# Attention over a long context on 8 cores: half-bank score steps, a fourth first-pass bank, and fewer, longer visits to the column-tiled matmuls

## The chip, the cores and the metric

The kernel runs on the 8 NeuronCores of one Trainium2 chip. Each core computes a quarter of the 1024 query rows of one of two batches (256 rows) and needs no other core's result. The metric is the device time of the slowest core, in microseconds. TensorE does matmuls (the profile shows weight loads apart, as PEld), ScalarE is ACT, VectorE is DVE, GpSimd is POOL, and SP issues nearly all DMA transfers. Matmul results go to PSUM, which has eight banks of 512 fp32 columns for 128 partitions.

## What is computed

```python
x = x + _L0_xattn_ref(_layernorm(x), ctx, ...)        # attention with one head over 2048 context rows
x = x + _L0_ffn_ref(_layernorm(x), ...)               # low-rank experts with a gate
x = x + _L1_xattn_ref(_layernorm(x), ctx, ctx, mask, ...)
#   16 heads of 32: q, k, v = split(x @ Wq + bq), split(ctx @ Wk + bk), split(ctx @ Wv + bv)
#   attn = softmax(q k^T / sqrt(32) + mask * -1e9);  out = concat(attn v) @ Wo + bo
x = x + _L1_ffn_ref(_layernorm(x), ...)               # 512 -> 128 -> 2048, gelu, 2048 -> 128 -> 512
```

## The kernel before, in words

Three stages follow one another on every engine. The first (to about 199 us) does block one and the keys, values and queries of the second attention. The second, `second_stage` (L1029 to L1365), is the attention with 16 heads, and the only one that the change alters. The third does the output projection (L1473) and the last feed-forward block.

The second stage works on four quads of four heads. Queries are 256 per head and core, keys 2048, in 16 key blocks of 128. Each quad has two passes over its scores.

- **First pass.** Per head, two query tiles of 128 by four chunks of 512 keys: 32 score tiles a quad. TensorE makes one (`score_tile`, L1102, queries as weights, 114 rows) into a PSUM bank of the ring `FIRST = (0, 1, 4)`, and DVE reads its row maximum (L1238). After the last tile of a quad DVE forms the shifts (`shift_of`), TensorE turns them (`turn_shift`, L1267), and DVE writes them as extra rows of the quad's queries (`move_shift`, L1193). Only then may the quad's second pass start. Quad 0's first pass has been done in the first stage (`early`), so that here there are 96 tiles, for quads 1 to 3, which run beside the second pass of the quad before.
- **Second pass.** 64 steps g (quad u = g // 16, key block kt = g % 16). `second(g)` makes the scores of four heads the other way round, keys on the partitions: four matmuls 128 keys by 256 queries (L1296) into a pair of banks, `SECOND[g % 2]` and the next, (2, 3) or (5, 6). It first waits for the exponential of step g - 2. ACT takes the exponential of both banks in one instruction (L1159, 128x1024) into one of `P_SLOTS = 4` buffers `exps`.
- **Values and sums.** `values(g)` (L1308) multiplies the exponentials with the values, in full fp32, as four column-tiled matmuls of 32 output columns, one for each head, which accumulate in the left half of bank 7 over the quad. The denominators are column sums: POOL adds the buffers of two steps (`pair_sum`, L1137, for the first 24 pairs), and `add_up` (L1315) multiplies the sum with ones, column-tiled too, into the right half of bank 7. In the last quad DVE adds pairs (L1199), then pairs of pairs (L1203), and the sums go to bank 4 (`sum_last`).
- **End of a quad.** ACT moves bank 7 out (`move_both`, L1151), DVE takes the reciprocals of the sums in four chunks (L1213), POOL scales (L1143), ACT adds the bias (L1167).

The order on TensorE is written out by hand. It goes by 32 periods of two steps. `first_pass_order` (L1009) places the tiles in three places of a period: two, two and one in the fullest (`QUAD1_SLOTS`, `LATER_SLOTS`), and the turn of quad u behind step 14 of the quad before.

```python
for p in range(PERIODS):
    second(2 * p)
    for x in beside[p][0]: first(x)
    second(2 * p + 1)
    for x in beside[p][1]: first(x)
    if p > 0: visit(p - 1)          # values(2p-2), values(2p-1) and a sum: column-tiled
    for x in beside[p][2]: first(x)
last_visit()
```

DVE follows the same order for its reads (L1248 to L1258), with the four reciprocals of the quad before in one period. ACT and POOL follow the steps. SP loads the keys of heads 10 to 15 into the slots of used heads when a quad's second pass is through (`load_head`, L1066).

## Time and profile before

| | |
|---|---|
| median of 3 runs | 341.91 us (341.56 to 342.31) |
| the profiled execution, its own time | 342.0 us |
| its span on the slowest core (core 1) | 340.2 us |
| spans of the eight cores | 338.8 to 340.2 us |
| granted TensorE clock | 1.0 on all cores, 2.4 GHz |
| second stage in the span | 199.9 to 309.0 us |

The page gives the busy time of each engine and the costliest groups of instructions. Fp32 matmuls of the column-tiled kind have two records each. A timeline merges equal instructions that follow each other and shows in square brackets how long the engine sat idle before them and what ended it. Matmuls overlap in the pipeline, so the spacing of their starts tells their cost and the shown duration does not.

### The profile page before, as it was taken

To read this page: it belongs to the slowest core of one execution; us is meant where nothing else is said; L and a number is where in the kernel's file an instruction comes from. 1 tells how busy PE (TensorE), PEld (TensorE's weight loads), DVE (VectorE), ACT (ScalarE), POOL (GpSimd) and SP (SyncE) were. 2 spreads that over 40 slices of the span, in tenths; PEclk is the share of its full clock that TensorE was granted. 3 is DMA by queue.
4 is the path that set the end of the run, shared out by engine and by line. 5 is a ranking of instruction groups with operands and counts; after the bars stand their busy time and mean duration, and the time that the engine had idled before them with its cause. 6 is when DMAs were issued, how large, how long until landed. Compare 5 with 4: busy or idle time off the path is not lost.

```text
span 340.2 us, 6286 instructions; the slowest of 8 cores (338.8 to 340.2 us)
## 1 busy us (share of the span) xinstructions
PE 325.6 (96%) x2373; PEld 256.0 (75%) x2373; DVE 221.3 (65%) x380; ACT 149.1 (44%) x234; POOL 115.2 (34%) x97
## 2 busy tenths in 40 slices
PE   1999999999999999999999999999999999999896
PEld 1798989898899987777888766667667666664795
DVE  5483855588737862644558898888877983885411
ACT  1373514304926451141311134566556555982463
POOL 5020301000760266560300007667657658200400
PEclk9999999999999999999999999999999999999999
DMA  6999999495999299850836119109505960000001
GB/s 171 312 313 297 107 218 346 106 212 143 122 251 220 101 189 215 201 106 0 176 94 144 54 52 191 31 18 228 131 0 142 308 204 0 2 2 0 4 15 49
DMA packets 24046, 46.56 MB, mean 137 GB/s; under 512 B 4778, under 2 KB 7850, under 8 KB 22332
## 3 DMA queue, kind: packets, MB, share of 16 engines
q1 hardware_dynamic: 23724, 46.14, 57.0%
q8 instruction: 20, 0.33, 0.4%
q14 instruction: 10, 0.08, 0.1%
q10 hardware_dynamic: 292, 0.01, 0.1%
HBM read 34.03 MB, written 8.93 MB: 126 GB/s over the span
## 4 chain that ended last, share of the span: by engine, by line
PE 88%; DVE 5%; POOL 2%; issue 1%; DMA 1%; ACT 1%; SPq 0%; DVEq 0%; POOLq 0%
PE ps L165 21%; PE ps L917 12%; PE ps L1102 9%; PE ps L1308 8%; PE ps L1296 8%; PE ps L877 7%; PE ps L951 7%; PE ps L1315 3%; DVE part_max L1238 3%; PE ps L894 3%; PE ps L1509 2%; PE ps L1503 2%; PE ps L1473 2%; PE ps L849 1%; DMA xs<-in_x 1%
## 5 line engine op out<-in xcount | busy, mean ns | idle before, releaser
L1159 ACT ACTIVATE exps<-ps 128x1024 f32<-128x1024 f32 x64 | 62.5, 1024 | 40.4 <-PE ps L1296 40.4
L1137 POOL TENSOR_TENSOR pair_sum<-exps,exps 128x1024 f32<-128x1024 f32 x24 | 57.3, 2386 | 65.3 <-ACT exps L1159 65.3
L1238 DVE TENSOR_REDUCE part_max<-ps 128x1 f32<-128x512 f32 x96 | 61.2, 680 | 12.6 <-PE ps L1102 12.2
L1102 PE MATMUL ps<-k_aug,q_aug 114*128 114x512 f32 x128 | 48.2, 430 | 1.8 <-DVE part_max L1238 0.9
L917 PE MATMUL ps<-w_kv,ctxT 128*128 128x512 f32 x192 | 48.5, 396 | 0.0
L165 PE MATMUL ps<-ctxT,w_kv 128*128 128x512 f32 x192 | 45.0, 391 | 0.0
L917 PEld LDWEIGHTS ps<-w_kv,ctxT 128*128 128x128 f32 x192 | 35.8, 188 | 8.5 <-issue 0.5
L1296 PEld LDWEIGHTS ps<-q_aug,k_aug 114*128 114x128 f32 x256 | 36.9, 188 | 6.8 <-issue 2.5
L165 PEld LDWEIGHTS ps<-ctxT,w_kv 128*128 128x128 f32 x192 | 35.6, 188 | 7.3
L1296 PE MATMUL ps<-q_aug,k_aug 114*128 114x256 f32 x256 | 40.2, 286 | 0.0
L1102 PEld LDWEIGHTS ps<-k_aug,q_aug 114*128 114x128 f32 x128 | 23.0, 188 | 16.0 <-DVE part_max L1238 12.2
L1308 PE MATMUL ps<-exps,v_sb 128*32 128x256 f32 x512 | 34.4, 385 | 0.0
L588 ACT ACTIVATE v_sb<-ps 128x512 f32<-128x512 f32 x16 | 9.5, 596 | 48.1 <-PE ps L917 48.1
L585 ACT ACTIVATE k_part<-ps,bk 128x512 fp32r<-128x512 f32 x16 | 10.9, 686 | 31.5 <-PE ps L165 28.7
L165 PEld LDWEIGHTS ps<-folded,ctxT 128*128 128x128 f32 x192 | 23.4, 189 | 0.2
L165 PE MATMUL ps<-folded,ctxT 128*128 128x258 f32 x192 | 23.5, 282 | 0.0
L785 DVE TENSOR_REDUCE early_max<-ps 128x1 f32<-128x1024 f32 x16 | 19.5, 1224 | 5.2 <-PE ps L1102 5.2
L1308 PEld LDWEIGHTS ps<-exps,v_sb 128*32 128x32 f32 x512 | 13.5, 109 | 12.4 <-issue 4.9
L737 DVE SCALAR_TENSOR_TENSOR k_part<-ps,bk,k_part 128x512 fp32r<-128x512 f32 x16 | 11.8, 739 | 16.9 <-ACT k_part L585 15.6
L951 PE MATMUL ps<-exps_high,ctx_high 128*128 128x258 f32 x64 | 18.3, 285 | 0.0
L951 PE MATMUL ps<-exps_high,ctx_low 128*128 128x258 f32 x64 | 18.1, 282 | 0.0
L951 PE MATMUL ps<-exps_low,ctx_high 128*128 128x258 f32 x64 | 18.0, 282 | 0.0
(199 smaller groups left out, 488.7 us busy)
## 6 DMA issues: line engine op xcount, KB each, us to landing
k_aug<-scratch_k SPq DMA_DIRECT2D x48, 256.0 KB
scratch_k<-k_part SPq DMA_DIRECT2D x32, 256.0 KB, 8.9
stage<-in_ctxT SPq DMA_DIRECT2D x4, 1024.0 KB, 16.9
stage<-in_ctx SPq DMA_DIRECT2D x4, 1024.0 KB, 9.3
q_aug<-q_part SPq DMA_DIRECT2D x48, 32.0 KB, 1.9
k_aug<-rows SPq DMA_DIRECT2D x10, 128.0 KB
w_q_v<-in_wq0T SPq DMA_DIRECT2D x4, 256.0 KB, 7.1
w_k<-in_wk SPq DMA_DIRECT2D x1, 1024.0 KB, 10.8
```

What stands on the lines that cost most here:

```text
L165: last = nc.tensor.matmul(out, w, x, start=(k == 0), stop=(k == len(pairs) - 1))
L737: v.scalar_tensor_tensor(out=k_part[1][slot % K_SLOTS][:, :], in0=ps[:, bank(step), :], scalar=bk1[:, step[2]:step[2] + 1], in1=k_part[0][ ...
L785: v.tensor_reduce(m.early_max[:, i // 2, i % 2:i % 2 + 1], ps[:, at:at + 2, :].rearrange("p n k -> p (n k)"), AX_X, ALU.max).then_inc(dve_ ...
L877: last = mm(out, w, x, start=(k == 0), stop=(k == len(pairs) - 1))
L917: last = mm(out, w, x, start=(j == 0), stop=(j == len(pairs) - 1))
L951: last = mm(ps[:, c, 0:NT], rows[a][:, k, cols(c)], exps[b][:, k, :], start=(n + k + i == 0), stop=(n == NCH - 1 and k == CT - 1 and i == ...
L1102: return nc.tensor.matmul(out, q_aug[u][:, h, cols(t)], k_aug[(u * HPQ + h) % HEAD_SLOTS][:, n * 512:(n + 1) * 512], start=True, stop=True)
L1137: nc.gpsimd.tensor_tensor(pair_sum[j % 2][:, :, :], probs[2 * j % P_SLOTS][:, :, :], probs[(2 * j + 1) % P_SLOTS][:, :, :], ALU.add).then_ ...
L1159: nc.scalar.activation(probs[g % P_SLOTS][:, :, :].rearrange("p (a b) q -> p a (b q)", a=2), ps[:, at:at + 2, :], ACT.Exp).then_inc(exp_do ...
L1238: v.tensor_reduce(part_max[:, h * QT + t, n:n + 1], ps[:, bank, :], AX_X, ALU.max).then_inc(first_read, 1)
L1296: last = mm(ps[:, SECOND[g % 2] + h // 2, h % 2 * OWN:(h % 2 + 1) * OWN], k_aug[(u * HPQ + h) % HEAD_SLOTS][:, cols(kt)], q_aug[u][:, h, : ...
L1308: last = mm(ps[h * HD:(h + 1) * HD, BOTH, 0:OWN], v_sb[kt // CT][:, kt % CT, (u * HPQ + h) * HD:(u * HPQ + h + 1) * HD], probs[g % P_SLOTS ...
```

## The change

The second pass goes by half steps of one bank: two heads' scores (two matmuls) go into one bank and ACT takes 128 exponentials of 128x512. The score banks are a ring of three, `SECOND = (2, 3, 5)`, and half step i waits for the exponential of the last half step in its bank. From the last quad on, when the first pass is through, the ring has six banks, (2, 3, 5, 0, 1, 6). The first pass has four banks, (0, 1, 4, 6), and four instead of three tiles ahead of step 0. Steps and visits are told apart: there is a visit after steps 4, 7, 10 and 13 of a quad and after the second step of the next one, with three, three, three, three and four steps of values and one, two, one, two and two pair sums. `P_SLOTS` is 6, with the two new buffers behind `small`, where the weight `v1` was placed; that goes to another offset. Tiles of quad 1 go two (sometimes three or four) a step over steps 0 to 11, those of a later quad 32 over 16 steps. The turn stays behind step 14. The reciprocals go one each to steps 4 to 7 of a quad, ACT's move ahead of the exponential of step 2, its bias behind that of step 12.

```diff
-P_SLOTS = 4
+P_SLOTS = 6
...
+    weights = [8 * tile, 8 * tile + tile // 2, 9 * tile, 9 * tile + tile // 2, small + 2 * tile, small + 2 * tile + tile // 2]
+    m.exps = [at(f"exps{i}", offset, [P, HPQ, OWN]) for i, offset in enumerate(weights)]
...
-    m.w = {"wo1": at("wo1", small, wide), "v1": at("v1", small + 2 * tile, [P, 1, FF]),
+    m.w = {"wo1": at("wo1", small, wide), "v1": at("v1", 3 * tile, [P, 1, FF]),
...
-MOVE_AT, INVERT_AT, SCALE_AT, BIAS_AT = 0, 1, 2, 3
-LED = 3
-QUAD1_SLOTS = {p: (2, 2, 1) for p in range(6)}
-LATER_SLOTS = {-2: (0, 1, 1), -1: (1, 1, 1), 0: (1, 1, 1), 1: (1, 2, 1), 2: (2, 2, 1), 3: (2, 2, 1), 4: (2, 2, 1),
-               5: (2, 2, 1)}
-TURN_PERIOD = QP - 1
+VISITS = {4: ((0, 3), (0,)), 7: ((3, 6), (1, 2)), 10: ((6, 9), (3,)), 13: ((9, 12), (4, 5)), 17: ((12, 16), (6, 7))}
+LAST_VALUES, LAST_SUM_AT = (12, 14), {7: 0, 10: 1, 15: 2}
+MOVE_STEP, INVERT_STEP, SCALE_AT, BIAS_STEP, TURN_STEP = 2, 4, 4, 12, 14
+LED = 4
+FIRST_QUAD = ((2, 0), (2, 0), (2, 0), (2, 0), (2, 1), (2, 0), (2, 0), (2, 1), (2, 0), (2, 0), (2, 2), (2, 0))
+EACH_QUAD = ((1, 0), (2, 1), (2, 0), (1, 0), (2, 0), (2, 1), (2, 0), (1, 0), (2, 1), (2, 0), (1, 0), (2, 1), (2, 0), (1, 0),
+             (2, 1), (2, 0))
+FIRST_TILES_STEP = 12
...
+def visit_after(g):
+    u, step = divmod(g, KT)
+    if g == STEPS - 1:
+        return u, LAST_VALUES, ()
+    if step + KT in VISITS and u > 0:
+        u, step = u - 1, step + KT
+    return (u, *VISITS.get(step, ((0, 0), ())))
...
-    FIRST, SECOND, BOTH, LAST_SUM = (0, 1, 4), (2, 5), 7, 4
+    FIRST, SECOND, BOTH, LAST_SUM = (0, 1, 4, 6), (2, 3, 5), 7, 4
+    LAST_RING, LAST_FROM = (2, 3, 5, 0, 1, 6), 2 * (STEPS - KT)
...
+    def half_bank(i):
+        return LAST_RING[(i - LAST_FROM) % len(LAST_RING)] if i >= LAST_FROM else SECOND[i % len(SECOND)]
+    def half_bank_used(i):
+        return next((j for j in range(i - 1, -1, -1) if half_bank(j) == half_bank(i)), None)
...
-            nc.scalar.activation(probs[g % P_SLOTS][:, :, :].rearrange("p (a b) q -> p a (b q)", a=2),
-                                 ps[:, at:at + 2, :], ACT.Exp).then_inc(exp_done, 1)
+            for half in range(2):
+                act.wait_ge(second_done, 2 * g + half + 1)
+                nc.scalar.activation(probs[g % P_SLOTS][:, 2 * half:2 * half + 2, :].rearrange("p b q -> p (b q)"),
+                                     ps[:, half_bank(2 * g + half), :], ACT.Exp).then_inc(exp_done, 1)
...
+        for g in range(STEPS):
+            for x in beside[g][0]:
+                first(x)
+            if g >= KT and INVERT_STEP <= g % KT < INVERT_STEP + CHUNKS:
+                invert(g // KT - 1, g % KT - INVERT_STEP)
+            for x in beside[g][1]:
+                first(x)
+            if g % 2 == 1 and POOL_PAIRS <= g // 2 < LAST_PAIR:
+                add_pairs(g // 2)
...
+            elif g == STEPS - KT:
+                pe.wait_ge(first_read, sh.first_count)
+            for half in range(2):
+                used = half_bank_used(2 * g + half)
+                if used is not None:
+                    pe.wait_ge(exp_done, used + 1)
+                for h in (2 * half, 2 * half + 1):
+                    last = mm(ps[:, half_bank(2 * g + half), h % 2 * OWN:(h % 2 + 1) * OWN],
+                              k_aug[(u * HPQ + h) % HEAD_SLOTS][:, cols(kt)], q_aug[u][:, h, :], start=True, stop=True)
+                last.then_inc(second_done, 1)
...
+        def visit(g):
+            u, (begin, end), pairs = visit_after(g)
+            for kt in range(begin, end):
+                values(u * KT + kt)
+            if u < QUADS - 1:
+                for j in pairs:
+                    sum_pair(u * QP + j)
+            elif g % KT in LAST_SUM_AT:
+                sum_last(LAST_SUM_AT[g % KT])
...
+        for g in range(STEPS):
+            second(g)
+            for x in beside[g][0]:
+                first(x)
+            visit(g)
+            for x in beside[g][1]:
+                first(x)
         last_visit()
```

The other edits only count `second_done` and `exp_done` in half steps.

## Rows read from the trace of the kernel before

**Rows 1.** The page: busy time of each engine over the span.
```profile
PE 325.6 (96%) x2373; PEld 256.0 (75%) x2373; DVE 221.3 (65%) x380; ACT 149.1 (44%) x234; POOL 115.2 (34%) x97
```

**Rows 2.** The page: the chain that ended last, by engine.
```profile
PE 88%; DVE 5%; POOL 2%; issue 1%; DMA 1%; ACT 1%; SPq 0%; DVEq 0%; POOLq 0%
```

**Rows 3.** Groups by line and shape, 199.8 to 309 us; busy us, mean ns.
```profile
L1296 PE MATMUL ps<-q_aug,k_aug 114*128 114x256 f32 x256 | 40.2, 286 | 0.0
L1102 PE MATMUL ps<-k_aug,q_aug 114*128 114x512 f32 x96 | 37.9, 438 | 1.8 <-DVE part_max L1238 0.9 <-issue 0.6
...
L1308 PE MATMUL ps<-exps,v_sb 128*32 128x256 f32 x512 | 34.4, 385 | 0.0
L1315 PE MATMUL ps<-pair_sum,ones 128*32 128x256 f32 x224 | 17.2, 379 | 0.3 <-POOL pair_sum L1137 0.3
...
L1315 PE MATMUL ps<-exps,ones 128*32 128x256 f32 x16 | 1.0, 379 | 0.0
```

**Rows 4.** Busy time by stretch: the opening and the last quad of the second stage.
```profile
199.88:206.51 6.63, 6.42 (x28) 4.13 (x29) 6.60 (x11) 3.69 (x4) 2.39 (x1) 1.00 0.40 93
...
287.50:308.97 21.47, 21.47 (x268) 13.82 (x264) 14.50 (x15) 18.01 (x20) 3.50 (x2) 1.00 0.01 2
```

**Rows 5.** Timeline of PE, one period with one tile: start us, us.
```profile
281.45 0.50 PE L1102 MATMUL ps<-k_aug,q_aug 114*128 114x512 f32 x1
281.79 1.10 PE L1296 MATMUL ps<-q_aug,k_aug 114*128 114x256 f32 x8
282.82 1.07 PE L1308 MATMUL ps<-exps,v_sb 128*32 128x256 f32 x16
283.71 0.61 PE L1315 MATMUL ps<-pair_sum,ones 128*32 128x256 f32 x8
284.25 0.38 PE L1296 MATMUL ps<-q_aug,k_aug 114*128 114x256 f32 x1
```

**Rows 6.** Busy time by period: us, then PE, PEld, DVE, ACT, POOL.
```profile
240.73:244.58 3.85, 3.85 (x41) 2.55 (x37) 3.17 (x5) 2.36 (x3) 2.45 (x3) 1.00 0.58 128
229.49:232.76 3.27, 3.27 (x40) 2.17 (x36) 2.50 (x4) 1.94 (x2) 2.28 (x2) 1.00 1.02 238
294.50:297.08 2.58, 2.58 (x36) 1.69 (x32) 2.48 (x2) 2.23 (x3) 0.32 (x1) 1.00 0.00 0
...
234.82:239.29 4.47, 4.02 (x38) 2.56 (x37) 4.47 (x9) 2.85 (x3) 2.48 (x2) 1.00 0.98 218
```

**Rows 7.** Timelines of DVE and PE: DVE's reads, a reciprocal, a shift, a waiting tile.
```profile
200.55 6.67 DVE L1238 TENSOR_REDUCE part_max<-ps 128x1 f32<-128x512 f32 x11
...
264.93 0.54 DVE L1213 RECIPROCAL inverse<-bo 128x64 f32<-128x64 f32 x1
...
268.06 0.50 PE L1102 MATMUL ps<-k_aug,q_aug 114*128 114x512 f32 x1 [0.47 <-DVE part_max L1238]
...
285.13 1.23 DVE L1193 TENSOR_TENSOR q_aug<-ps,block 16x1024 fp32r<-16x1024 f32 x1 [1.75 <-PE ps L1267]
```

**Rows 8.** Timeline of PE: a sum that waits for POOL.
```profile
286.91 0.64 PE L1315 MATMUL ps<-pair_sum,ones 128*32 128x256 f32 x8 [0.34 <-POOL pair_sum L1137]
```

**Rows 9.** Timelines of ACT, and of PE in the last quad.
```profile
65.51 0.69 ACT L585 ACTIVATE k_part<-ps,bk 128x512 fp32r<-128x512 f32 x1 [2.03 <-PE ps L165]
66.09 2.18 ACT L546 ACTIVATE ctx_high<-stage 128x512 fp32r<-128x512 f32 x4
...
241.74 1.96 ACT L1159 ACTIVATE exps<-ps 128x1024 f32<-128x1024 f32 x2 [2.50 <-PE ps L1296]
243.60 0.50 ACT L1167 ACTIVATE o_all<-o_all,bv 128x256 f32<-128x256 f32 x1
...
290.25 0.60 ACT L1151 ACTIVATE bo<-ps 128x512 f32<-128x512 f32 x1
...
292.21 1.36 PE L1296 MATMUL ps<-q_aug,k_aug 114*128 114x256 f32 x8
...
294.50 1.22 PE L1296 MATMUL ps<-q_aug,k_aug 114*128 114x256 f32 x8
```

More of the change, by code:

```diff
@@ L1009, in first_pass_order @@
+EACH_QUAD = ((1, 0), (2, 1), (2, 0), (1, 0), (2, 0), (2, 1), (2, 0), (1, 0), (2, 1), (2, 0), (1, 0), (2, 1), (2, 0), (1, 0),
+             (2, 1), (2, 0))
+FIRST_TILES_STEP = 12
 def first_pass_order():
-    beside = [[[], [], []] for _ in range(PERIODS)]
+    beside = [[[], []] for _ in range(STEPS)]
     before = []
     for u in range(1, QUADS):
-        start = (u - 1) * QP
         tiles = [("tile", u, h, t, n) for h in range(HPQ) for t in range(QT) for n in range(NCH)]
-        slots = QUAD1_SLOTS if u == 1 else LATER_SLOTS
-        places = [(start + p, place) for p, counts in slots.items() for place, n in enumerate(counts) for _ in range(n)]
+        counts, start = (FIRST_QUAD, 0) if u == 1 else (EACH_QUAD, (u - 2) * KT + FIRST_TILES_STEP)
@@ L1020, in first_pass_order @@
         if u == 1:
             before, tiles = tiles[:LED], tiles[LED:]
-        assert len(places) >= len(tiles)
-        for tile, (p, place) in zip(tiles, places):
-            beside[p][place].append(tile)
-        beside[start + TURN_PERIOD][0].insert(0, ("turn", u))
-    return before, beside
+        places = [(start + i, place) for i, both in enumerate(counts) for place, n in enumerate(both) for _ in range(n)]
+        assert len(places) == len(tiles), (len(places), len(tiles))
+        for tile, (g, place) in zip(tiles, places):
+            beside[g][place].append(tile)
@@ L1029, in second_stage @@
+    for u in range(1, QUADS):
+        beside[(u - 1) * KT + TURN_STEP][0][0:0] = [("turn", u)]
+    return before, beside
+def visit_after(g):
[5 more added lines that the diff above has]
+    return (u, *VISITS.get(step, ((0, 0), ())))
 def second_stage(nc, d, s, sh, m, sem):
     ps = sh.ps
-    FIRST, SECOND, BOTH, LAST_SUM = (0, 1, 4), (2, 5), 7, 4
+    FIRST, SECOND, BOTH, LAST_SUM = (0, 1, 4, 6), (2, 3, 5), 7, 4
+    LAST_RING, LAST_FROM = (2, 3, 5, 0, 1, 6), 2 * (STEPS - KT)
@@ L1048, in second_stage @@
     before, beside = first_pass_order()
-    first_order = before + [x for period in beside for place in period for x in place]
+    first_order = before + [x for step in beside for place in step for x in place]
     first_at = {x: i for i, x in enumerate(first_order)}
@@ L1153, in scalar @@
         for g in range(STEPS):
-            act.wait_ge(second_done, g + 1)
+            if g % KT == MOVE_STEP and g >= KT:
+                move_both(g // KT - 1)
             if g >= P_SLOTS:
@@ L1247, in vector @@
             first(x)
-        for p in range(PERIODS):
-            inverts = list(range(CHUNKS)) if p % QP == INVERT_AT and p >= QP else []
-            for place in beside[p]:
-                for x in place:
-                    first(x)
-                    if inverts:
-                        invert(p // QP - 1, inverts.pop(0))
-            for i in inverts:
-                invert(p // QP - 1, i)
-            if POOL_PAIRS <= p < LAST_PAIR:
-                add_pairs(p)
+        for g in range(STEPS):
[7 more added lines that the diff above has]
+                add_pairs(g // 2)
         divide_last()
@@ L1289, in second @@
                 pe.wait_ge(first_read, first_at[("turn", u)] + 1)
[L1290 to L1292 removed]
+            if g == 0:
                 pe.wait_ge(shift_moved, 1)
                 pe.wait_ge(sh.act_done, ACT_AT[("v", NCH - 1, CT - 1)])
[L1295 to L1298 removed]
+            elif g == STEPS - KT:
[8 more added lines that the diff above has]
+                last.then_inc(second_done, 1)
         def values(g):
@@ L1328, in sum_last @@
             add_up(pair_sum[j % 2], LAST_SUM, 0, i == 0, False).then_inc(sums_done, 1)
-        def visit(p):
-            values(2 * p)
-            values(2 * p + 1)
-            if p < POOL_PAIRS:
-                sum_pair(p)
-            elif p > POOL_PAIRS + 1 and p % 2 == 0:
-                sum_last((p - POOL_PAIRS) // 2 - 1)
+        def visit(g):
[7 more added lines that the diff above has]
+                sum_last(LAST_SUM_AT[g % KT])
         def last_visit():
@@ L1351, in tensor @@
             first(x)
-        for p in range(PERIODS):
-            second(2 * p)
-            for x in beside[p][0]:
+        for g in range(STEPS):
+            second(g)
+            for x in beside[g][0]:
                 first(x)
-            second(2 * p + 1)
-            for x in beside[p][1]:
-                first(x)
-            if p > 0:
-                visit(p - 1)
-            for x in beside[p][2]:
+            visit(g)
+            for x in beside[g][1]:
                 first(x)
```

42 lines of the change are left out of this document (15 added, 27 removed).

## The prediction

> **What bounds the kernel now.** I read the page's busy shares first: TensorE is busy 96% of the span, its weight loads overlap that, and DVE is next with 65% [rows 1]. The chain that ended last says the same: 88% of it is PE, and DVE, POOL and ACT together are 8% [rows 2]. So time can only come from fewer or shorter TensorE pieces, or from its waits. The changed stage lasts from the first score tile at 199.88 us to the first output projection at 308.97 us [rows 4], 109.09 us. Its groups give what TensorE must do whatever the order [rows 3]: 96 first-pass tiles, 256 score matmuls (64 steps of four), 512 records of values (64 steps of eight), and 224 + 16 records of sums (30 groups of eight).
>
> The prices are in single periods. The one of 281.45 us [rows 5] holds one tile, eight score matmuls, two steps of values and one sum, and lasts 2.80 us. A period with three tiles takes 3.27 us [rows 6], so a tile is (3.27 − 2.80) / 2 = 0.235 us. Eight score matmuls take the time between 281.79 and the visit less its entry, 0.118 each, 0.47 a step. Values of two steps take 282.82 to 283.71 = 0.89, 0.43 a step; the sum takes 283.71 to 284.25 = 0.54, that is 0.43 and 0.11 more. Then 2.80 − 0.235 − 0.945 − 1.295 = **0.325 us** is what going into and out of the column-tiled matmuls costs: about 0.09 before the first values, 0.11 after the last sum, 0.1 on the first matmul that follows (0.34 instead of 0.235, 281.45 to 281.79), and the rounding. A visit pays this once, however long it is.
>
> The stage's own waits are the rest. A period with five tiles should take 2.80 + 4 × 0.235 = 3.74 and takes 3.85 [rows 6]; its fifth tile waits for a bank of three. There are ten such. The two periods that hold the four reciprocals last 4.47 us each; with five and four tiles they should take 3.74 and 3.50. In the second of them a tile waits 0.47 us for DVE [rows 7]. The opening takes 6.63 us [rows 4] for 12 tiles (2.82), four steps (1.89) and the entry (0.09), so 1.83 is waiting: DVE reads a tile every (6.67 − 0.68) / 10 = 0.60 us [rows 7], slower than TensorE makes them. At 286.91 a sum waits for POOL, with TensorE idle 0.34 [rows 8]; the last matmul before is shown 0.38 long [rows 3] and would have been followed after 0.2, so the wait is 0.34 + 0.2 = 0.54.
>
> **Part 1, fewer visits.** Before, 31 visits are entered (period 1 to 31; the last visit follows on without a switch). After, quads 1 to 3 have five each (after steps 4, 7, 10, 13 and the second step of the next quad), the last has four and the closing one: 20. The matmuls in them are the same. 11 × 0.325 = **−3.6 us**. TensorE is the chain, so this is on the path.
>
> **Part 2, four banks for the first pass.** After each visit DVE has caught up. With seven tiles in three steps the sixth tile needs the second one's read, done 0.6 us before, so the ten waits of 0.11 go (−1.1). Reciprocals now come one a step, and a stretch of four steps with nine tiles is about 8.6 us of TensorE against 9 × 0.60 + 4 × 0.45 = 7.2 of DVE (a reciprocal adds 0.4 to 0.5, as its row is 0.54 [rows 7]): −0.73 − 0.97 = −1.7. DVE stays the cover here; without it these 1.7 come back. The opening now has 14 tiles before its first visit and the last needs the tenth read, 200.55 + 6.0 + 0.05 = 206.6, so the visit starts near 207.0 where work alone gives 205.6: 1.4 of waiting instead of 1.83, −0.4. The summed waits removed here are **−3.2 us**.
>
> **Part 3, half steps.** There are 128 exponentials of 128x512 instead of 64 of 128x1024. The old ones take 1.03 us and follow each other after 0.93 (1.96 − 1.03) [rows 9]. No half one is in the trace. Its spacing is bounded below by half of 0.93 = 0.46 (nothing fixed), and above by the 0.69 of a 128x512 with a bias operand and no overlap. Nearest are the copy of the same shape out of PSUM, 0.60, less the overlap of 0.10 seen between exponentials, and the four 128x512 in 2.18, (2.18 − 0.60) / 3 = 0.53. I take 0.51. ACT then has 1.02 a step against 1.7 of TensorE in quads 1 to 3, so as an engine it is covered. But the ring has three half banks: the second half of the third step in a cycle waits for the exponential of the first half of the second. Counted from the end of a visit: tile, first half at 0.34, its exponential at 0.34 + 0.12 + 0.28 + 0.04 = 0.78, the third one at 0.78 + 2 × 0.51 = 1.80, with its own 0.60 and 0.05 for the signal ended at 2.45; with two tiles, then one, in the cycle TensorE wants that bank at 2.22. That is 0.23 of waiting, in seven cycles of quads 2 and 3: **+1.6 us**. (Cycles of two and two tiles want it at 2.45: nothing.) Steps 44 and 45 have no tiles beside them: another **+0.4**. At a spacing of 0.46 the seven cost 1.0; at 0.69, 4.8.
>
> The Trainium skill (ScalarE: Activation LUTs, section What ACT_TABLE_LOAD costs) speaks against splitting: each ACTIVATE has a fixed 186 ns, of which back-to-back ones hide 93, so by its figures a half has a spacing of 0.52 and a length of 0.61. The trace agrees for the whole ones (1.03 and 0.93). By that page the sum would be some 0.2 us higher.
>
> In the last quad the ring has six halves, three steps, and there is nothing beside: a cycle of three steps, values and a sum is 1.42 + 1.30 + 0.43 + 0.33 = 3.5 of TensorE against 3.06 of ACT. ACT's 32 halves, one move (0.60) and one bias (0.50) [rows 9] sum to 17.4 in a quad that took 21.47 [rows 4]. It is covered, and two waits for banks, seen where eight score matmuls span 1.36 instead of 1.22 [rows 9], go (−0.3).
>
> **Part 4, the turn of the shift.** It stays behind step 14, but the visit between it and step 16 is gone. It is 1.23 us on DVE, and started at 285.13 just after its transpose [rows 7]; before, the visit at 285.50 hid it. Now, from the end of the visit after step 13: tile, step 14, transpose done near 1.1; DVE, busy with the tile until 1.22, writes until 2.45. TensorE has two tiles, step 15 and one tile, and is at step 16 by 2.1: +0.45, twice. At quad 4 it has only steps 46 and 47 and arrives at 1.1, while the write ends at 2.1: +1.0. **+1.9 us**. Queued behind is everything on TensorE; ACT starves with it. Bounds: 0 if DVE takes it at once and step 15 stretches by ring waits anyway, 3.7 (three times 1.23) if all is exposed.
>
> **Part 5, pairs and queues.** POOL's 2.4 us sums are now due twice in some visits. Pair 2 can start when step 5's exponential is done, about 1.9 us into the cycle, and is due near 5.0; pair 5 of quad 3 is tight (+0.1); pairs 6 and 7, 4.8 us after a visit, are due after 5.3. So the 0.54 of POOL waiting shrinks to 0.1: −0.4. DVE has the same seven sums in the last quad, and the sum due at step 58 is ready 0.4 before it. Six buffers let exponentials run to the next visit; ACT never waits for values. SP's key loads wait for the same steps as before, and the first tile that needs such a key (the one of head 10) comes four steps later, as before. The counts of the semaphores double at no cost; the weights' new place moves no load.
>
> **Sum.** Switches, waits removed, ring, steps 44 and 45, the last quad's waits, turns, POOL: −3.6 − 3.2 + 1.6 + 0.4 − 0.3 + 1.9 − 0.4 = **−3.6 us**. The profiled execution took 342.0 us, 1.8 around its 340.2 span and 0.1 over the median 341.9. So 342.0 − 3.6 = **338.4 us**. The same prices rebuild the stage of before: 96 × 0.235 + 64 × 0.47 + 94 × 0.43 = 93.4 of work (94 groups: 64 of values, 30 of sums), 32 × 0.325 = 10.4 of switches (31 visits and the projection behind the last) and 5.5 of waits (1.83 + 1.1 + 1.7 + 0.54 + 0.3), 109.3 where 109.09 was measured.
>
> **Rivals.**
> *The new waits are larger*: the turn is fully exposed and the ring costs 0.4 a cycle; +1.8 and +1.2, less what the turn's wait gives back to ACT: about 340.8. For it: DVE is busy 3.17 of the 3.85 us of such a period [rows 6]. Against: it is idle after each visit.
> *The new waits hardly show*, because the ring's wait is absorbed where DVE or the turn would wait: 338.4 − 3.0 = 335.4. For it: I add waits of one engine one by one. Against: most lie in different cycles.
> *The change doesn't do what it says*: the 0.325 is not paid per visit but grows with the groups in it. Then the −3.6 falls out, the other terms cancel, and the time is 342.0. Against it stand the equal prices in periods of one, three and no tiles (2.58 without a tile [rows 6]).
> *Slower: ACT becomes the bound through the half exponentials.* Place: L1159, the ring's third bank and all of the last quad. At a spacing of 0.69 seven cycles wait 0.68 (4.8 instead of 1.6), two wait 0.45 (+0.9), and the last quad is 32 × 0.69 + 1.1 + 0.5 + 1.0 = 24.7 where 21.6 was planned (+3.1): 338.4 + 7.2 = 345.6. It decides from about 0.62: at 0.60 it is 341.4. For it: ACT is busy 18.0 of the last 21.47 us already. Against: 0.53 and 0.60 [rows 9].
>
> **Numbers.** A measurement of this kernel can tell 0.2%, 0.7 us. My forecast has 0.60 (336.6 to 340.0), the larger waits 0.14, the smaller 0.08, nothing 0.07, slower 0.11. Faster 0.60 + 0.14 + 0.08 = 0.82 less 0.01 of its edge, 0.81; same 0.08; slower 0.11. The range 335.6 to 341.6 takes in the larger waits and leaves out slower, most of nothing and part of the smaller ones.
>
> **What would show it.** Twenty entries to values, each 0.33 of the PE timeline; tiles no longer waiting for DVE after the opening; exponentials of 128x512 near 0.60 long; PE waiting for ACT inside the third step of cycles in quads 2 and 3, and for DVE's 1.23 ahead of steps 16, 32 and 48; a last quad near 20.5 plus the values that it inherits. I am wrong if half exponentials follow each other at over 0.6, if sums wait for POOL, or if the stage is not about 105.5 us long.

## The result, and the profile of the changed kernel

The changed kernel takes 343.57 us (343.32 to 343.87, six runs) where the kernel before, timed beside it, takes 341.81: ratio 1.005, 95% interval 1.0037 to 1.0063. It is **slower by about 1.8 us**. I had forecast 338.4, with 0.11 for slower. A second measurement on another chip gave 1.0049 (1.0034 to 1.0065). On one of the three chips used further below, most executions of every kernel, the kernel before included (360.4 us there), have a granted TensorE clock of about 0.81 from 20 to 160 us but of 1.0 in the second stage, so kernels are compared by their ratio to the kernel before on the same chip and by the length of the second stage.

The page of the changed kernel: busy time by engine, and the chain that ended last.

```profile
PE 325.7 (95%) x2373; PEld 258.9 (76%) x2373; DVE 223.5 (65%) x380; ACT 152.1 (45%) x298; POOL 115.2 (34%) x97
...
PE 85%; DVE 8%; ACT 2%; issue 2%; DMA 1%; POOL 1%; DVEq 0%; ACTq 0%
```

TensorE's work is the same as in [rows 1], but its part of the chain has fallen from 88 to 85%, DVE's has risen from 5 to 8 and ACT's from 1 to 2 [rows 2]. The time is in waits.

Groups of the changed kernel's second stage by line: busy us, mean ns, then the idle time ahead and who ended it.

```profile
L1191 ACT ACTIVATE exps<-ps 128x512 f32<-128x512 f32 x128 | 66.0, 611 | 33.9 <-PE ps L1327 33.3
...
L1327 PEld LDWEIGHTS ps<-q_aug,k_aug 114*128 114x128 f32 x256 | 37.9, 188 | 10.5 <-ACT exps L1191 3.9 <-DVE q_aug L1222 2.2 <-issue 1.2
...
L1132 PEld LDWEIGHTS ps<-k_aug,q_aug 114*128 114x128 f32 x96 | 17.0, 188 | 9.0 <-issue 5.1 <-DVE part_max L1267 3.3
```

Against the kernel before, the score matmuls' weight loads wait longer (10.5 instead of 6.8 us), those of the tiles less (9.0 instead of 14.4), and a half exponential is 0.611 us long.

To say where the time went I summed, over the second stage, the distance from each matmul's start to the next one's and took off what the kind costs undisturbed (tile 0.235, score 0.118, a group of four column-tiled records, two of which make a step's values or one sum, 0.216, transpose 0.03). The work so counted is 93.47 us in both kernels. The stage runs from the first tile to the first projection matmul:

```
us                                       before    changed   difference
stage                                    109.10    110.62      +1.52
entering and leaving visits (31, 20)       9.42      6.06      -3.36
opening, before the first visit            1.73      1.38      -0.35
tiles that wait for DVE                    2.62      0.80      -1.82
inside steps: banks and late weight loads  0.49      5.23      +4.74
ahead of steps 16, 32, 48 (the turn)       0.00      1.87      +1.87
sums that wait for POOL or DVE             0.53      1.43      +0.90
rest                                       0.84      0.38      -0.46
```

The three lines below the stage's are the gain that the change was good for, 5.5 us. The next three took 7.5 back. Of the 1.76 us of the whole time the stage has 1.52.

I call the steps from one visit to the next a cycle, and count quads from 1 here as in the prediction, so that quad 2 is steps 16 to 31. A cycle of quad 2 in the changed kernel (steps 18 to 20), timeline of PE: a tile, three steps with two, one and two tiles behind them, the visit, and the tile behind the visit.

```profile
234.08 0.50 PE L1132 MATMUL ps<-k_aug,q_aug 114*128 114x512 f32 x1
234.42 0.64 PE L1327 MATMUL ps<-q_aug,k_aug 114*128 114x256 f32 x4
234.89 0.63 PE L1132 MATMUL ps<-k_aug,q_aug 114*128 114x512 f32 x2
235.36 0.73 PE L1327 MATMUL ps<-q_aug,k_aug 114*128 114x256 f32 x4
235.93 0.39 PE L1132 MATMUL ps<-k_aug,q_aug 114*128 114x512 f32 x1
236.15 0.91 PE L1327 MATMUL ps<-q_aug,k_aug 114*128 114x256 f32 x4
236.91 0.63 PE L1132 MATMUL ps<-k_aug,q_aug 114*128 114x512 f32 x2
237.46 1.50 PE L1339 MATMUL ps<-exps,v_sb 128*32 128x256 f32 x24
238.78 0.61 PE L1346 MATMUL ps<-pair_sum,ones 128*32 128x256 f32 x8
239.33 0.50 PE L1132 MATMUL ps<-k_aug,q_aug 114*128 114x512 f32 x1
```

The first step takes 0.47 us (234.42 to 234.89), the second 0.57, the third 0.76. The weight loads of that third step show what happens, timeline of PEld:

```profile
236.07 0.30 PEld L1327 LDWEIGHTS ps<-q_aug,k_aug 114*128 114x128 f32 x2
236.56 0.30 PEld L1327 LDWEIGHTS ps<-q_aug,k_aug 114*128 114x128 f32 x2 [0.19 <-ACT exps L1191]
```

The wait itself lengthens the step by 0.15 us. But while TensorE waits for the bank, the weight load behind the wait isn't pulled ahead either, so the load and then the next matmul come one behind the other: 0.10 more. In the second step the bank comes so late that there is no wait to see, and yet the 0.10 is lost. A cycle loses 0.10 + 0.15 + 0.10 = 0.35 us.

The turn, timelines of DVE and PE around step 16: the write that step 16 waits for.

```profile
227.71 1.23 DVE L1222 TENSOR_TENSOR q_aug<-ps,block 16x1024 fp32r<-16x1024 f32 x1
...
229.00 0.74 PE L1327 MATMUL ps<-q_aug,k_aug 114*128 114x256 f32 x4 [0.48 <-DVE q_aug L1222]
```

In the last quad, timelines of DVE and PE: DVE's queue and the sum behind it.

```profile
294.19 1.23 DVE L1228 TENSOR_TENSOR pair_sum<-exps,exps 128x1024 f32<-128x1024 f32 x1 [1.77 <-ACT exps L1191]
295.44 1.22 DVE L1232 TENSOR_TENSOR pair_sum<-pair_sum,pair_sum 128x1024 f32<-128x1024 f32 x1
296.59 0.96 DVE L1242 RECIPROCAL inverse<-bo 128x64 f32<-128x64 f32 x2
297.46 1.16 DVE L1228 TENSOR_TENSOR pair_sum<-exps,exps 128x1024 f32<-128x1024 f32 x1
298.54 0.95 DVE L1242 RECIPROCAL inverse<-bo 128x64 f32<-128x64 f32 x2
299.41 1.16 DVE L1228 TENSOR_TENSOR pair_sum<-exps,exps 128x1024 f32<-128x1024 f32 x1
300.60 1.63 DVE L1232 TENSOR_TENSOR pair_sum<-pair_sum,pair_sum 128x1024 f32<-128x1024 f32 x1
...
302.29 0.64 PE L1346 MATMUL ps<-pair_sum,ones 128*32 128x256 f32 x8 [1.23 <-DVE pair_sum L1232]
```

DVE works without a gap from 294.19 to 302.23, with two reciprocals ahead of each of two pair sums. The sum due at 300.88 starts at 302.29, 1.41 us late.

### The profile page after: what moved, and what is told of

Its sections match the earlier page's. It is cut to its first block, busy times and chain, and to the rows that moved or that the text cites. A ratio compares the mean times of both kernels' runs of the same rounds, so it can differ in the third digit from the quotient of the medians.

```text
span 341.8 us, 6347 instructions; the slowest of 8 cores (340.6 to 341.8 us)
## 1 busy us (share of the span) xinstructions
PE 325.7 (95%) x2373; PEld 258.9 (76%) x2373; DVE 223.5 (65%) x380; ACT 152.1 (45%) x298; POOL 115.2 (34%) x97
## 4 chain that ended last, share of the span: by engine, by line
PE 85%; DVE 8%; ACT 2%; issue 2%; DMA 1%; POOL 1%; DVEq 0%; ACTq 0%
PE ps L165 21%; PE ps L918 12%; PE ps L1132 8%; PE ps L878 7%; PE ps L1327 7%; PE ps L1339 7%; PE ps L952 7%; DVE part_max L1267 3%; PE ps L1346 3%; PE ps L895 3%; PE ps L1538 2%; PE ps L1532 2%; PE ps L1502 2%; PE ps L850 1%; DMA xs<-in_x 1%
## 5 line engine op out<-in xcount | busy, mean ns | idle before, releaser
L1191 ACT ACTIVATE exps<-ps 128x512 f32<-128x512 f32 x128 | 66.0, 611 | 33.9 <-PE ps L1327 33.3
L1267 DVE TENSOR_REDUCE part_max<-ps 128x1 f32<-128x512 f32 x96 | 60.3, 680 | 11.6 <-PE ps L1132 10.8
L1132 PE MATMUL ps<-k_aug,q_aug 114*128 114x512 f32 x128 | 45.6, 418 | 0.7 <-issue 0.6
L1327 PE MATMUL ps<-q_aug,k_aug 114*128 114x256 f32 x256 | 44.3, 295 | 1.7 <-DVE q_aug L1222 0.9
L1327 PEld LDWEIGHTS ps<-q_aug,k_aug 114*128 114x128 f32 x256 | 37.9, 188 | 10.5 <-ACT exps L1191 3.9
L1339 PE MATMUL ps<-exps,v_sb 128*32 128x256 f32 x512 | 32.1, 383 | 0.0
L1339 PEld LDWEIGHTS ps<-exps,v_sb 128*32 128x32 f32 x512 | 14.6, 109 | 12.1 <-issue 2.3
## 6 DMA issues: line engine op xcount, KB each, us to landing
w_k<-in_wk SPq DMA_DIRECT2D x1, 1024.0 KB, 10.5
```

The lines of the kernel that those rows point to most:

```text
L1132: return nc.tensor.matmul(out, q_aug[u][:, h, cols(t)], k_aug[(u * HPQ + h) % HEAD_SLOTS][:, n * 512:(n + 1) * 512], start=True, stop=True)
L1191: nc.scalar.activation(probs[g % P_SLOTS][:, 2 * half:2 * half + 2, :].rearrange("p b q -> p (b q)"), ps[:, half_bank(2 * g + half), :], A ...
L1267: v.tensor_reduce(part_max[:, h * QT + t, n:n + 1], ps[:, bank, :], AX_X, ALU.max).then_inc(first_read, 1)
L1327: last = mm(ps[:, half_bank(2 * g + half), h % 2 * OWN:(h % 2 + 1) * OWN], k_aug[(u * HPQ + h) % HEAD_SLOTS][:, cols(kt)], q_aug[u][:, h, ...
L1339: last = mm(ps[h * HD:(h + 1) * HD, BOTH, 0:OWN], v_sb[kt // CT][:, kt % CT, (u * HPQ + h) * HD:(u * HPQ + h + 1) * HD], probs[g % P_SLOTS ...
```

## Experiments

My theory after the result: three separate waits took the gain back, too few half banks (with the weight loads that a wait exposes), the turn's write, and DVE's queue in the last quad. The rivals: half steps cost by themselves through ACT, or merging visits saves nothing. The kernels ran on three chips in groups of four, each beside the kernel before. The group on the second chip is the turn right behind the visit, its combination with the others, the four half banks, and the visits alone.

```
                               stage us   ratio to before (95%)
kernel before                   109.10    1
changed kernel                  110.62    1.0050 (1.0037 to 1.0063)
changed kernel, second time     110.58    1.0049 (1.0034 to 1.0065)
reciprocals later               109.96    1.0018 (1.0008 to 1.0029)
turn before the visit           116.51    1.0215 (1.0201 to 1.0228)
tile between the halves         108.74    0.9988 (0.9979 to 0.9996)
these three together            115.19    1.0208 (1.0171 to 1.0244)
turn right behind the visit     110.67    1.0042 (1.0027 to 1.0058)
four half banks, three first    110.01    1.0022, from the medians 361.19 and 360.39
visits alone                    114.98    1.0168 (1.0154 to 1.0183)
halves alone                    110.27    1.0025 (1.0014 to 1.0036)
between, reciprocals, bias      107.59    0.9966 (0.9952 to 0.9980)
the same, turn behind visit     107.82    0.9951 (0.9932 to 0.9969)
and tiles off the turn          106.14    0.9912 (0.9898 to 0.9925)
```

**Reciprocals later.** In the last quad they go to steps 8 to 11.

```diff
-            if g >= KT and INVERT_STEP <= g % KT < INVERT_STEP + CHUNKS:
-                invert(g // KT - 1, g % KT - INVERT_STEP)
+            at = 2 * INVERT_STEP if g >= STEPS - KT else INVERT_STEP
+            if g >= KT and at <= g % KT < at + CHUNKS:
+                invert(g // KT - 1, g % KT - at)
```

> The reciprocals of the third quad go to steps 8 to 11 of the last quad instead of 4 to 7. Theory (DVE's queue is late): in the changed kernel DVE works without a gap from 294.19 to 302.24, 1.9 us of it in four reciprocals, and TensorE waits 1.41 us for the pair of pairs behind them. With the reciprocals out of its way the sum is ready in time and the run is 1.4 us shorter than the changed kernel, near 342.2. Rival (the sum is late because the exponentials of steps 52 to 55 are late, by ACT and its half steps): the wait stays above 1 us and the time within 0.4 of 343.6.

The stage is 0.66 us shorter, half of what I expected. The wait of 1.41 is gone, so DVE's queue was its cause, not ACT. But a new one of 0.65 came at the end. Timelines of ACT and PE in this kernel:

```profile
304.56 0.51 ACT L1196 ACTIVATE o_all<-o_all,bv 128x256 f32<-128x256 f32 x1 [1.07 <-POOL o_all L1173]
304.97 3.02 ACT L1191 ACTIVATE exps<-ps 128x512 f32<-128x512 f32 x6
...
306.09 0.64 PE L1340 MATMUL ps<-exps,v_sb 128*32 128x256 f32 x8 [0.47 <-ACT exps L1191]
```

Later reciprocals made POOL's scaling later, ACT's bias stood waiting for it, and the last exponentials stood behind the bias. In the kernels further below that are named with the bias, it goes behind the last exponential.

**Turn before the visit.** The turn stands one step ahead, behind the tiles of step 13.

```diff
-MOVE_STEP, INVERT_STEP, SCALE_AT, BIAS_STEP, TURN_STEP = 2, 4, 4, 12, 14
+MOVE_STEP, INVERT_STEP, SCALE_AT, BIAS_STEP, TURN_STEP = 2, 4, 4, 12, 13
...
-        beside[(u - 1) * KT + TURN_STEP][0][0:0] = [("turn", u)]
+        beside[(u - 1) * KT + TURN_STEP][0].append(("turn", u))
```

> The turn of the shift goes one step ahead, to the end of the tiles behind step 13, just before the visit. Theory (DVE's 1.23 us write is exposed ahead of steps 16, 32 and 48): the gaps of 0.65, 0.62 and 0.95 us and the 0.1 us late matmuls behind them go, about 2.9 us, less what the ring of three half banks takes back once these steps follow faster; I expect 1.7 to 2.9 us less than the changed kernel, 340.7 to 341.9. Rival (these gaps stand in for waits on the exponentials, which would come anyway): under 0.8 us less.

Both theories missed: the stage grew by 5.9 us. Timelines of DVE, POOL and PE, then the busy time by stretch (the length, PE, PEld, DVE, ACT and POOL with their counts, then the granted clock, the DMA share and GB/s):

```profile
222.06 2.36 POOL L1167 TENSOR_TENSOR pair_sum<-exps,exps 128x1024 f32<-128x1024 f32 x1 [2.14 <-ACT exps L1191]
...
223.09 1.35 DVE L1214 TENSOR_SCALAR shift_hi<-row_max 128x8 fp32r<-128x8 f32 x1
...
224.87 0.29 PE L1294 MATMUL ps<-ident,shift 128*112 128x128 f32 x1 [1.28 <-DVE shift L1217]
```

```profile
225.00:229.00 4.00, 4.00 (x41) 1.74 (x40) 2.75 (x4) 0.00 (x0) 0.11 (x1) 0.57 0.00 0
229.00:232.00 3.00, 3.00 (x21) 2.50 (x18) 2.40 (x4) 2.09 (x5) 2.27 (x1) 1.00 0.00 0
```

The write is hidden now and nothing waits ahead of step 16. But the shift isn't ready at step 13, and TensorE stands still for 1.4, 1.5 and 2.0 us (5.0 together). After the first of them the granted clock fell in the visit that followed, to a mean of 0.57 over four microseconds, so mostly the lower level of 1.2 GHz, and the groups of four records there start 0.43 us apart instead of 0.216: another 1.7 us. The other cores bear this out: cores 0 and 6 have three stops of like length, a clock of 1.0 throughout and a stage of 114.6, the other six have the lower clock behind one stop each and 116.0 to 116.5. The shift is late by its first small operation, 8 elements a partition, 1.35 us long here and 0.17 at the first quad's turn, where POOL has no sum; it ends with POOL's pair sum (224.42 and 224.44).

**Tile between the halves.** Work, banks and instructions are unchanged, only one tile moves in between.

```diff
-        def second(g):
+        def second(g, between=()):
...
+                if half == 0:
+                    for x in between:
+                        first(x)
...
-            second(g)
-            for x in beside[g][0]:
+            second(g, beside[g][0][:1])
+            for x in beside[g][0][1:]:
```

> One first-pass tile goes between the two half steps instead of behind them; work, banks and instructions are the same. Theory (the ring of three half banks is short by the distance between a half step and the third one behind it, and each wait also exposes a weight load of 0.1 us): the second halves come 0.2 us later relative to their bank, the 3.3 us of waits inside steps that have tiles go almost fully; 2.5 to 3.3 us less than the changed kernel, 340.3 to 341.1. Rival (ACT's half exponentials are the limit, not the distance): within 0.8 us of the changed kernel, since ACT's work is the same.

1.88 us less, against 2.5 to 3.3. In the cycles with tiles the waits of 0.15 and one of the two exposed weight loads are gone (the other stayed, 0.10 to 0.11 in each). The second half of the third step now starts 0.23 behind its tile, and the next tile 0.26 behind it, timeline of PE in this kernel:

```profile
235.88 0.39 PE L1132 MATMUL ps<-k_aug,q_aug 114*128 114x512 f32 x1
236.11 0.42 PE L1327 MATMUL ps<-q_aug,k_aug 114*128 114x256 f32 x2
236.37 0.39 PE L1132 MATMUL ps<-k_aug,q_aug 114*128 114x512 f32 x1
```

It tells the distance in the ring from ACT's speed: ACT's work is the same, and TensorE's waits for it fell. What is left of the 5.23 is 3.18, about half of it around steps 44 to 49, which have no tile to put between.

**The three together.**

> The three edits together. If the three waits are separate causes, their gains add: 1.4 + 2.4 + 3.0 = 6.8 us less than the changed kernel, near 336.8, so 5 us faster than the kernel before, with 20 visits at 0.31 us each showing as saved. If the rival holds that merging visits saves nothing by itself, the result is no better than 341.8.

They didn't add, because the turn before the visit brings its stops: 1.8, 1.8 and 2.5 us, and the lower clock behind the first and the last. That edit was dropped.

**Turn right behind the visit.**

```diff
-MOVE_STEP, INVERT_STEP, SCALE_AT, BIAS_STEP, TURN_STEP = 2, 4, 4, 12, 14
+MOVE_STEP, INVERT_STEP, SCALE_AT, BIAS_STEP, TURN_STEP = 2, 4, 4, 12, 13
...
-        beside[(u - 1) * KT + TURN_STEP][0][0:0] = [("turn", u)]
+        beside[(u - 1) * KT + TURN_STEP][1][0:0] = [("turn", u)]
```

> The turn of the shift stands right behind the visit after step 13 instead of behind step 14: half a step earlier than in the changed kernel, and with DVE idle when it comes. Theory (DVE's write is exposed ahead of steps 16, 32 and 48, and the turn before the visit failed only because the shift was not ready there, a wait of 1.4 to 2.0 us each time): no such wait now, the gaps of 0.65 and 0.62 go, the one of 0.95 shrinks to about 0.2, 1.5 to 2.2 us less than the changed kernel, near 341.7. The granted clock stays at 1.0. Rival (the gap is a wait that comes in any case): within 0.7 of 343.6.

No gain at all (110.67). Timeline of DVE and PE in this kernel, whose second stage starts 18 us later than in the timelines above:

```profile
241.66 1.37 DVE L1214 TENSOR_SCALAR shift_hi<-row_max 128x8 fp32r<-128x8 f32 x1
...
243.22 1.88 DVE L1267 TENSOR_REDUCE part_max<-ps 128x1 f32<-128x512 f32 x3
...
244.28 0.32 PE L1294 MATMUL ps<-ident,shift 128*112 128x128 f32 x1
...
245.13 1.23 DVE L1222 TENSOR_TENSOR q_aug<-ps,block 16x1024 fp32r<-16x1024 f32 x1
...
246.40 4.87 DVE L1267 TENSOR_REDUCE part_max<-ps 128x1 f32<-128x512 f32 x8
```

The turn's transpose comes a tile and a step earlier, but DVE isn't idle for it, as I had assumed: the long small operation has pushed three reads so late that they end at 245.10, and the visit ends at 244.28. The write starts at 245.13, and eight reads stand behind it. The waits only moved, from the scores of step 16 to the tiles of steps 15 to 17 (0.24, 0.27, 0.14 and 0.19). At the third turn, without tiles, step 48 still waits 0.24 for the write, and ring waits took the place of the rest.

**Between, reciprocals and bias, without and with the turn behind the visit.** The edits are those above, and the bias.

```diff
-            if g % KT == BIAS_STEP and g >= KT:
+            if g % KT == (KT - 1 if g >= STEPS - KT else BIAS_STEP) and g >= KT:
```

> Tile between the halves, last reciprocals and bias later, the turn where the changed kernel has it. The run with the turn right behind the visit kept its waits (0.24 + 0.27 + 0.14 + 0.19 around steps 15 to 18 instead of 0.65 + 0.2), and with a tile between the halves it waited 0.69 at a tile. Theory (there the bound is DVE's amount of work around the turn, 1.23 us and the reads, not the turn's place): the second stage is within 0.5 of the 107.8 us of the kernel with all four edits. Rival (the turn's place matters): 109 us or more.

> The turn right behind the visit, a tile between the half steps, the last reciprocals at steps 8 to 11 and the bias of the third quad behind the last exponential instead of behind that of step 60 (with the reciprocals later, ACT waited 1.07 us for POOL there and the last values waited 0.65). If the waits are separate causes, stage two is 110.6 - 1.4 - 1.9 - 1.8 = 105.5 us long and the run takes about 338.5, 3.4 less than the kernel before. If instead merging the visits brings nothing by itself, it stays at 341.8 or above.

107.59 and 107.82: the turn's place is worth nothing either way, and the other three edits bring 3.0 us against the changed kernel. With 20 visits this stage is 1.5 us shorter than before, so the package can pay. That merging pays by itself isn't isolated: the 3.36 us less on entries are measured, but no run has these edits with the 31 visits. I had put 105.5 for the four; the turn's 1.8 is what is missing, and some 0.3 of a last sum.

**Tiles off the turn.** All four edits, and tiles moved away from steps 14 to 17.

```diff
-EACH_QUAD = ((1, 0), (2, 1), (2, 0), (1, 0), (2, 0), (2, 1), (2, 0), (1, 0), (2, 1), (2, 0), (1, 0), (2, 1), (2, 0), (1, 0),
-             (2, 1), (2, 0))
+EACH_QUAD = ((1, 0), (2, 1), (1, 0), (1, 0), (1, 0), (2, 1), (2, 0), (2, 0), (2, 1), (2, 0), (2, 0), (2, 1), (2, 0), (2, 0),
+             (2, 1), (1, 0))
```

> All four edits, and in each of the later quads two of the eight tiles that stand around the turn (steps 14 to 17) and one of the last step move to the middle steps of the later cycles. Theory (DVE's amount of work around the turn is the bound there): the waits of 0.7 at the tile behind step 15 and of 0.2 ahead of the next visit go, twice, 1.2 to 1.8 us less than with all four edits, a second stage near 106.3. Rival (DVE takes the same time wherever its reads are): 107.8 or more, with waits of tiles in the later cycles.

106.14, as expected, but only in part for the reason given. Tiles wait 0.18 us in all for DVE instead of 2.08, and summed by place the waits and switches around the turns (steps 14 to 17 and 30 to 33) fall by 1.05 us: that is the theory's part, and the load that DVE had there. Another 0.81 goes in the cycles that took the tiles: with a second tile in their middle step the third step starts later, and six of the seven lose the late weight load that they had kept (0.10 each). Steps 44 to 49 lose 0.22 more. Ahead of steps 16 and 32 there is still 0.47 and 0.48, and it is not the ring but the turn's write. Timelines of DVE and PE in this kernel:

```profile
226.32 1.23 DVE L1222 TENSOR_TENSOR q_aug<-ps,block 16x1024 fp32r<-16x1024 f32 x1
...
227.60 0.51 PE L1328 MATMUL ps<-q_aug,k_aug 114*128 114x256 f32 x2 [0.31 <-DVE q_aug L1222]
```

This kernel is the fastest, 0.9912 of before, **about 3.0 us faster than the kernel before** and 4.7 faster than the changed one. Its groups by line show ACT idle 29.5 us for scores instead of 33.9, and the tiles' weight loads waiting 5.5 instead of 9.0:

```profile
L1191 ACT ACTIVATE exps<-ps 128x512 f32<-128x512 f32 x128 | 66.3, 613 | 29.5 <-PE ps L1328 29.1
...
L1132 PEld LDWEIGHTS ps<-k_aug,q_aug 114*128 114x128 f32 x95 | 17.9, 189 | 5.5 <-issue 2.9 <-DVE part_max L1267 1.9
```

**Four half banks, three first-pass banks.**

```diff
-    FIRST, SECOND, BOTH, LAST_SUM = (0, 1, 4, 6), (2, 3, 5), 7, 4
+    FIRST, SECOND, BOTH, LAST_SUM = (0, 1, 4), (2, 3, 5, 6), 7, 4
-    LAST_RING, LAST_FROM = (2, 3, 5, 0, 1, 6), 2 * (STEPS - KT)
+    LAST_RING, LAST_FROM = (2, 3, 5, 6, 0, 1), 2 * (STEPS - KT)
```

> Bank 6 goes from the first pass (back to three) to the half steps (four, as many as the two pairs of before). Theory (three half banks are too few): the waits on exponentials inside steps, about 3.3 us with the exposed weight loads, vanish; tiles wait for DVE instead, whose three banks are empty after the 2.4 us of a visit: five tiles within 2.2 us against reads 0.6 us apart make 0.3 to 0.6 us of waiting a cycle, 12 cycles, 4 to 6 us. So 0.5 to 3 us slower than the changed kernel, 344 to 346.5. Rival (the first pass never needed the fourth bank): 340.3, 3.3 us less.

The waits inside steps went from 5.23 to 0.28 us, which confirms them as waits for a bank in a ring of three; as the code has the same waits as in the changed kernel, it also shows that a wait whose bank is long free costs nothing. Tiles' waits rose from 0.80 to 3.54, scores behind a waiting tile and tiles behind the turn lose 1.4 more, the opening 0.6, so the stage is 0.6 shorter, on neither side of what I wrote. The fourth bank is worth about as much to the scores as to the tiles.

**Visits alone.** Visits and buffers of the changed kernel, whole steps in pairs of banks, exponentials of 128x1024, three first-pass banks.

```diff
-    FIRST, SECOND, BOTH, LAST_SUM = (0, 1, 4, 6), (2, 3, 5), 7, 4
+    FIRST, SECOND, BOTH, LAST_SUM = (0, 1, 4), (2, 5), 7, 4
...
-                used = half_bank_used(2 * g + half)
-                if used is not None:
-                    pe.wait_ge(exp_done, used + 1)
+            if g >= 2:
+                pe.wait_ge(exp_done, g - 1)
...
```

> Twenty visits and six buffers as in the changed kernel, but whole steps in two pairs of banks with one exponential of 128x1024 each, and three first-pass banks, as before. Theory: the 20 entries save 3.4 us of switching here too, the turn costs its 2.4 and the late sum of the last quad 1 to 1.4 too, the waits on half exponentials go, and tiles wait for DVE as in the ring of four and three: 344 to 347. Rival (the half steps are what costs, merging is a gain by itself): below 341.5.

The stage is 5.9 us longer than before, and by its ratio the run is near 347.6: slower as the theory has it, but past its upper end of 347. The rival (below 341.5) fell, and the last quad was a surprise. Timeline of PE there:

```profile
319.99 1.22 PE L1325 MATMUL ps<-q_aug,k_aug 114*128 114x256 f32 x8
...
321.93 0.74 PE L1325 MATMUL ps<-q_aug,k_aug 114*128 114x256 f32 x4 [0.72 <-ACT exps L1190]
322.60 1.50 PE L1337 MATMUL ps<-exps,v_sb 128*32 128x256 f32 x24
```

Three steps between visits with room for two: the third waits 0.88 beyond its time, four times over, and loses 0.10 more on a weight load. With two pairs of banks the merged visits of the last quad cost more than they save; a ring of three pairs there was not tried.

**Halves alone.** The 31 visits of before, with halves and the two rings of the changed kernel.

```diff
-    FIRST, SECOND, BOTH, LAST_SUM = (0, 1, 4), (2, 5), 7, 4
+    FIRST, SECOND, BOTH, LAST_SUM = (0, 1, 4, 6), (2, 3, 5), 7, 4
+    LAST_RING, LAST_FROM = (2, 3, 5, 0, 1, 6), 2 * (STEPS - KT)
...
```

> The kernel before with its 31 visits, periods, places and four buffers, but with half steps of one bank, the ring of three half banks (six in the last quad) and four first-pass banks. Theory (three half banks wait only where three steps stand between visits; with two steps a period the ring is as long as a period asks): no waits on exponentials inside steps, the tiles' waits for DVE of before mostly gone, the turn hidden by its visit, so the second stage is 1 to 3 us shorter than the 109.1 of before. Rival (half steps cost by themselves, through ACT's second fixed part and a second wait per step on TensorE): the stage is longer than 109.1.

My theory fell: 1.17 us longer, not 1 to 3 shorter. The tiles' waits are gone (2.62 to 0.06), but steps lose 5.29 instead of 0.49, without three steps between visits. The second step of a period waits about 0.45 where no tile stands between the two steps, up to 0.23 where one does, and not at all with two; in each case the late weight load adds 0.10. So the length came out as the rival has it, which named ACT's second fixed part and the second wait on TensorE. Timeline of PE in this kernel:

```profile
224.29 0.51 PE L1309 MATMUL ps<-q_aug,k_aug 114*128 114x256 f32 x2 [0.29 <-ACT exps L1168]
```

It is the same wait for a bank of the ring. Three half banks are a step and a half ahead, where the two pairs of before were two. Neither cause of the rival carries it: two half exponentials follow each other in 2 × 0.49 = 0.98 us where a whole one took 0.93, and the four half banks above have the second wait too and lose 0.28. The changed kernel differs from this one in its visits, buffers and places, and is 0.35 us longer: the entries that it saves were spent on the turn's write and the late sum.

**The changed kernel again.** The same kernel on the third chip of the experiments, beside the halves alone and the two last ones with mended waits.

> The changed kernel itself, so that it stands on the same chip beside the three others: a ratio of 1.005 to before is expected, and a second stage of 110.6 us.

Ratio 1.0049 and a stage of 110.58, against 1.0050 and 110.62 the first time. So ratios and stages of these two chips can be set beside each other; on the second chip the changed kernel was not run.

## Why the prediction was wrong

**Fewer visits: right.** −3.6 forecast, −3.36 measured: an entry costs 0.30 us in both kernels, where I had 0.325. The stage with 20 visits became 3 us shorter than before once most of the waits were out of the way.

**Four banks for the first pass: right in kind, too large.** −3.2 forecast with the opening, −2.17 measured. Before, the tiles' waits together were 2.62, where my pieces of 1.1 and 1.7 take off 2.8, and 0.80 of them stayed.

**Half steps: the step that failed.** I priced +1.6 in seven cycles, "(Cycles of two and two tiles want it at 2.45: nothing.)", +0.4 at steps 44 and 45 and −0.3 in the last quad, +1.7; measured is +4.74. The mechanism was right as far as it went, and so was nearly the spacing of the exponentials. A line of ACT's timeline in the changed kernel shows six:

```profile
234.93 3.04 ACT L1191 ACTIVATE exps<-ps 128x512 f32<-128x512 f32 x6
```

One is 0.61 long, so they follow each other after (3.04 − 0.61) / 5 = 0.49, where I took 0.51. The size was off, because I counted only the wait. Each late bank also exposes the weight load behind it, 0.10 us, even where the wait is nothing. In the seven cycles the wait itself is 0.15, less than my 0.23, and two late loads add 0.20: 0.35 a cycle. Steps 44 and 45 lose 0.6 where I had 0.4, the cycles of quad 1 0.83 and steps 46 to 49 about 0.7, where I had nothing. The Trainium skill (TensorE: Matmul & The Clock Gate, section Part 2: What happens when you issue a matmul) says that the queue pulls weight loads ahead of matmuls in flight; the rows show that a wait in between ends that.

**The turn: right in place and cause, its sum in part by luck.** +1.9 forecast, 1.87 measured, at all three places, but as 0.65, 0.62 and 0.61 where I had 0.45, 0.45 and 1.0; before the third, TensorE comes later, as it waits 0.34 for the ring. What it would take to get it back I had wrong twice: DVE isn't idle behind the visit.

**Pairs and queues: wrong in sign.** −0.4 forecast, +0.90 measured. POOL's wait went as I said; but "the sum due at step 58 is ready 0.4 before it" left the four reciprocals out of DVE's queue, which the change put between the pair sums, 1.9 us.

**The rival that came true** was none of those listed. "Slower" had ACT's spacing over 0.62, and it is 0.49. Nearest is "the new waits are larger", which I held to 340.8 and so to a gain. With the measured terms in my own sum, −3.36 − 2.17 + 4.74 + 1.87 + 0.90 − 0.46 = +1.52. The new waits of the half steps and the turn came to 6.6 us where I had 1.7 + 1.9 = 3.6. A range that allowed the double of these would have reached zero.

What stays open: whether the six-bank ring, begun at step 44, where the first pass is through, would give back the 2.0 us that the fastest kernel still loses to the ring at steps 44 to 49, and what the three mended waits are worth with the 31 visits. Neither was tried.

## What to carry to other kernels

A wait in front of a matmul costs its length and the weight load that could no longer be hidden; count both, and count every place where a buffer arrives just in time, not only those where it arrives late. When an order is loosened to save a fixed cost, the work that was hidden behind the removed pieces (a shift's write, reciprocals in a queue) has to be given another cover, by its engine's whole queue and not by its own length. A ring is measured by the distance in time between an entry and its reuse: one tile moved between two half steps, with nothing else changed, brought 1.9 us.

## What was unexpected of the hardware

A weight load of 114x128 that stands behind a wait adds 0.10 us to the matmul behind (0.225 from start to start instead of 0.118). It is not only so behind exponentials: in the opening of the changed kernel every second tile starts as its bank comes free (DVE's read ended at 203.17, the tile started at 203.22), and the score behind it comes 0.10 late.

A short stop of TensorE can be followed by the lower granted clock. With the turn before the visit, a stop of 1.4 us was: a mean of 0.57 over the four microseconds from 225 us, then 1.0 again, and the visit behind it was 1.7 us longer, more than the stop itself. It is no rule, though: of this kernel's 24 stops of 1.4 to 2.0 us on the eight cores 6 were followed by it, and of the 24 of 1.8 to 2.5 us with the three edits together 15 were.

DVE's small operation that forms the high part of the shift takes 0.17 us where POOL is not adding a pair (the first quad's, in every run). Where it starts during POOL's addition with more than 0.15 us of that left, it ends 0.03 us after POOL does, on all cores of all the runs, and so takes 1.35 to 2.36 us. The longest is in the fastest kernel, timelines of POOL and DVE:

```profile
250.05 2.39 POOL L1167 TENSOR_TENSOR pair_sum<-exps,exps 128x1024 f32<-128x1024 f32 x1 [1.06 <-ACT exps L1191]
...
250.11 2.36 DVE L1214 TENSOR_SCALAR shift_hi<-row_max 128x8 fp32r<-128x8 f32 x1
```

At the second and third turn of the kernel before (slowest core) it starts when POOL has 0.1 us left, and takes 0.17. Reads of PSUM by DVE beside POOL's addition keep their 0.63 to 0.69, and reciprocals of 128x64 their 0.5. The Trainium skill (GPSIMD Engine Reference, section Specifications) says that the two engines share interfaces to SBUF, and that DVE instructions in a 2-port mode or with two SBUF inputs contend there. The common end fits that, but no run here shows which mode this instruction takes, or that the interface is the cause.
